# Tile 1's last quad behind the first products, and small work of VectorE moved to ScalarE

## What was changed

In `ORDER`, q13 moves from in front of g0 to behind g0 and m00, tile 0's first moves. The eviction of q12 moves from VectorE to ScalarE. ScalarE makes the selectors 3 to 10, clears three of the four parts of `pairs`, and writes the padding of tile 1, all of which VectorE did; ScalarE copies zeros where VectorE used memsets. The moves of tile 0 are cut after ScalarE's 12th piece, not its 14th. Three semaphores carry the split.

```diff
-    q12 q13 g0 m00 l0 m01 g1 m10 q20 ...
+    q12 g0 m00 q13 l0 m01 g1 m10 q20 ...
...
-QUADS_BY_DVE = ("q12", "q20", "q22", "q30", "q31", "q32", "q33")
+QUADS_BY_DVE = ("q20", "q22", "q30", "q31", "q32", "q33")
...
-CUTS = {0: (20, 14), 1: (10, 10)}
+CUTS = {0: (20, 12), 1: (10, 10)}
...
             def gram(t):
                 wait_turns(pe, last_turn(t) if t else turn("onehot", 0, FULL - 1))
-                if t:
-                    pe.wait_ge(s_pad, t)
+                if t < 2:
+                    pe.wait_ge(s_padA, t + 1)
                 else:
-                    pe.wait_ge(s_pad0, 1)
+                    pe.wait_ge(s_pad, t - 1)
...
                 if k > AHEAD:
-                    pe.wait_ge(s_sel, 2)
+                    pe.wait_ge(s_selA, 1)
...
         # VectorE
-            selectors(AHEAD + 1, ONEHOT)
-            clear(0, PAIR_CHUNKS // 2)
...
                 if step == "gram" and t == 0:
-                    pad(1)
-                    clear(PAIR_CHUNKS // 2, PAIR_CHUNKS)
-                    dve.wait_ge(s_clear, PAIR_CHUNKS)
+                    clear(CLEARS, PAIR_CHUNKS)
+                    dve.wait_ge(s_clear, PAIR_CHUNKS - CLEARS)
+                    dve.wait_ge(s_clearA, CLEARS)
...
         # ScalarE
+            def pad(t):
+                nc.scalar.copy(embT[:, t * P:(t + 1) * P, NF:SLOT],
+                               zeros[:, 0:P].unsqueeze(2).to_broadcast([P, P, SLOT - NF])).then_inc(s_padA, 1)
+
+            def clear(first, end):
+                for c in range(first, end):
+                    nc.scalar.copy(pairs[:, c, :], zeros[:]).then_inc(s_clearA, 1)
...
             less(0)
             high_parts(0)
             less(1)
+            act.wait_ge(s_ident, 1)
+            selectors(nc.scalar.copy, AHEAD + 1, ONEHOT, s_selA)
             high_parts(0, 1)
             less(2)
+            clear(0, 1)
             high_parts(1)
             high_parts(1, 1)
+            clear(1, CLEARS)
...
+                if step == "gram" and t == 0:
+                    pad(1)
```

More of the change, by code:

```diff
@@ L47 @@
 FILLS = 3
+CLEARS = 3
 ONEHOT_TABLES = [f for f in range(NTAB) if VOCAB[f] == TROWS][:ONEHOT]
@@ L120 @@
     o0 o1 o2 q00 o3 q01 o4 r0 o5 q02 o6 q03 o7 q10 o8 q11 o9
-    q12 q13 g0 m00 l0 m01 g1 m10 q20 q21 m11 q22 a00 a01 a02 q23 a03 g2 m2 b0 q30 a10 a11 a12 a13 c0 q31 b1 q32
+    q12 g0 m00 q13 l0 m01 g1 m10 q20 q21 m11 q22 a00 a01 a02 q23 a03 g2 m2 b0 q30 a10 a11 a12 a13 c0 q31 b1 q32
     a20 a21 q33 c1 g3 m3 a22 a23 zt b2 f3 zh z1 z2 c2
@@ L290, in build @@
         s_lastquad = sem("s_lastquad")
-        s_pad0 = sem("s_pad0")
+        s_padA = sem("s_padA")
+        s_selA = sem("s_selA")
+        s_clearA = sem("s_clearA")
         s_rest = sem("s_rest")
@@ L640, in move_turned, with selectors @@
             copy(dst, src).then_inc(done, 1)
+        def selectors(copy, first, end, done):
+            copy(sel[:, first:end, :],
+                 ident[:, first:end].unsqueeze(2).to_broadcast([P, end - first, TP])).then_inc(done, 1)
         def move_last_slots(copy):
@@ L713, in _ @@
             dve.wait_ge(s_ident, 1)
[L714 to L718, removed]
+            selectors(nc.vector.tensor_copy, 0, AHEAD + 1, s_sel)
             dve.wait_ge(s_idrow, 16)
@@ L795, in _ @@
             nc.scalar.copy(scratch[:], zeros[:, 0:1])
-            nc.scalar.copy(embT[:, 0:P, NF:SLOT], zeros[:, 0:P].unsqueeze(2).to_broadcast([P, P, SLOT - NF])).then_inc(s_pad0, 1)
+            def pad(t):
[4 more added lines that the diff above has]
+                    nc.scalar.copy(pairs[:, c, :], zeros[:]).then_inc(s_clearA, 1)
+            pad(0)
             def less(k):
@@ L851, in _ @@
                     if t == 0:
-                        act.wait_ge(s_clear, PAIR_CHUNKS)
+                        act.wait_ge(s_clear, PAIR_CHUNKS - CLEARS)
+                        act.wait_ge(s_clearA, CLEARS)
                     if t == LAST:
```

## The computation

```python
e = jnp.stack([tbl_f[ids[:, f]] for f in range(26)], axis=1)      # [512, 26, 128]
all_emb = jnp.concatenate([bottom[:, None, :], e], axis=1)        # [512, 27, 128]
gram = jnp.einsum('bfd,bgd->bfg', all_emb, all_emb)
z = gram[:, triu_i, triu_j]                                       # 351 pairs
h = jnp.concatenate([z, bottom], axis=1)
h = jnp.maximum(h @ W_top1 + b_top1, 0.0)                         # 512
h = jnp.maximum(h @ W_top2 + b_top2, 0.0)                         # 256
y = h @ W_top3
```

## The kernel as it stood

| what | value |
|---|---|
| time, median of 3 runs | 107.86 us (107.77 to 107.87) |
| profiled execution, its own time | 107.88 us |
| span of the profile | 106.1 us |
| TensorE matmul (PE) busy | 97.7 us, 92% |
| VectorE (DVE) busy | 78.2 us, 74% |
| ScalarE (ACT) busy | 71.3 us, 67% |
| GpSimd (POOL) busy | 63.8 us, 60% |
| granted TensorE clock | full in all 40 slices |
| chain that ended last, largest shares | POOL 31%, PE 25%, issue 12%, DVE 12%, ACT 11%, DMA 6% |

### One profiled run, no edit

How to read it: one execution, slowest core, us unless ns; L and a number is a source line. 1 busy time by engine, 2 the same in 40 slices (tenths; PEclk the granted TensorE clock), 3 DMA queues, 4 the chain that set the end, 5 groups by cost and what they waited for, 6 DMA issues and landing times.

```text
span 106.1 us, 2672 instructions
## 1 busy us (share of the span) xinstructions
PE 97.7 (92%) x1034; PEld 83.9 (79%) x1034; DVE 78.2 (74%) x177; ACT 71.3 (67%) x173; POOL 63.8 (60%) x69
## 2 busy tenths in 40 slices
PE   5969999999999999991999989999999979989992
PEld 1338788888888888891999979889997959988991
DVE  5799999999969989989649889904984223885211
ACT  4866599899899896871248769954994232898121
POOL 3777777777787787777777777777777700000000
PEclk9999999999999999999999999999999999999999
DMA  1589999999784973556221227222222100000000
GB/s 29 178 212 241 233 260 230 243 250 215 221 199 113 256 229 53 143 114 185 56 56 49 56 58 240 57 66 56 56 49 53 49 25 6 0 9 0 0 0 1
DMA packets 6087, 12.05 MB, mean 114 GB/s; under 512 B 2040, under 2 KB 3052, under 8 KB 6074
## 3 DMA queue, kind: packets, MB, share of 16 engines
q1 hardware_dynamic: 4068, 7.79, 27.5%
q0 software_dynamic: 1984, 4.07, 16.7%
q10 hardware_dynamic: 22, 0.02, 0.1%
HBM read 11.87 MB, written 0.00 MB: 112 GB/s over the span
## 4 chain that ended last, share of the span: by engine, by line
POOL 31%; PE 25%; issue 12%; DVE 12%; ACT 11%; DMA 6%; DVEq 0%
POOL emb L398 31%; DVE pairs L660 10%; PE all_ps L496 9%; ACT pairs L660 9%; PE all_ps L509 6%; DMA emb<-in_tbl,idx 4%; PE all_ps L537 4%; PE all_ps L439 2%; DMA idx<-in_ids 2%; ACT h L823 2%; PE all_ps L612 2%; PE all_ps L505 1%; DVE embT L709 1%; DVE embT L640 1%; PE all_ps L551 1%
## 5 line engine op out<-in xcount | busy, mean ns | idle before, releaser
L398 POOL DMA_INDIRECT emb<-in_tbl,idx x62 | 63.0, 1016 | 20.1 <-issue 18.6
L446 PE MATMUL all_ps<-pick,hi 125*128 125x512 f32 (+1 forms) x96 | 34.6, 370 | 1.0 <-DVE lo L692 1.0
L448 PE MATMUL all_ps<-pick,lo 125*128 125x512 f32 (+1 forms) x96 | 33.9, 364 | 0.0
L660 DVE COPY pairs<-all_ps 27x128 f32<-27x128 f32 (+10 forms) x86 | 23.0, 267 | 10.4 <-PE all_ps L496 7.8
L687 DVE TENSOR_SCALAR pick<-idb,rowid 125x1024 fp32r<-125x1024 f32 x40 | 29.2, 762 | 1.8 <-PE all_ps L448 1.2
L660 ACT COPY pairs<-all_ps 27x128 f32<-27x128 f32 (+9 forms) x90 | 22.2, 247 | 11.4 <-PE all_ps L496 9.2
L446 PEld LDWEIGHTS all_ps<-pick,hi 125*128 125x128 f32 x96 | 18.1, 188 | 4.5 <-issue 1.5
L640 ACT COPY embT<-all_ps 128x512 f32<-128x512 f32 (+1 forms) x20 | 17.5, 945 | 5.9 <-PE all_ps L448 3.1
L448 PEld LDWEIGHTS all_ps<-pick,lo 125*128 125x128 f32 x96 | 18.1, 189 | 2.7
L509 PE MATMUL all_ps<-pairs,w1p 128*128 128x128 f32 x128 | 16.4, 275 | 0.0
L509 PEld LDWEIGHTS all_ps<-pairs,w1p 128*128 128x128 f32 x128 | 15.3, 192 | 0.0
(11 more groups left out here) (43 smaller groups left out, 53.6 us busy)
## 6 DMA issues: line engine op xcount, KB each, us to landing
raw<-in_tbl SPq DMA_DIRECT2D x10, 448.0 KB
w1p<-in_w_pairs SPq DMA_DIRECT2D x4, 256.0 KB, 3.8
emb<-in_tbl,idx POOLq DMA_INDIRECT x62, 4.1
raw<-in_tbl SPq DMA_DIRECT2D x10, 52.0 KB
w2s<-in_w SPq DMA_DIRECT2D x1, 512.0 KB
raw<-in_tbl SPq DMA_DIRECT2D x2, 224.0 KB
bot<-in_bottom SPq DMA_DIRECT2D x1, 256.0 KB, 9.2
w1b<-in_w_bottom SPq DMA_DIRECT2D x1, 256.0 KB, 3.7
```

The source lines that it names most:

```text
L398: pool.indirect_dma_start(emb[:, t % 2, slot - FIRST_GATHERED, :], None, tables[f], bass.IndirectOffsetOnAxis(ap=idx[:, t, f:f + 1], axis= ...
L446: nc.tensor.matmul(acc, hi[:, k % SPLITS, chunk, :], pick[:, c, half, first:end], start=(c + half == 0), stop=False)
L448: last = nc.tensor.matmul(acc, lo[:, k % SPLITS, chunk, :], pick[:, c, half, first:end], start=False, stop=(chunk == CHUNKS - 1))
L660: copy(dst.rearrange("p g (k m) -> p g k m", k=BANKS)[:, :, banks], src.rearrange("p k m g -> p g k m")[:, :, banks]).then_inc(done, 1)
```

## Expected

The prediction took the gather chain to bound the end, so TensorE's roughly 2 us gained in the middle would become waiting; only 0.1 to 0.3 us off the chain could count, giving 107.70 us, range 107.35 to 107.95.

## Measured

The kernel now needs 1.0% less time.

The changed kernel takes 106.59 us (106.50 to 106.82, four runs) against 107.87 us; the ratio is 0.9895 with a 95% interval of 0.9862 to 0.9929. The profiled execution took 106.82 us with a span of 105.0 us, 1.1 us under the span before.

A forecast was written before the change was run, and what follows sets the result against it.

The forecast's parts named there:

- the path: All 62 gathers, issued by GpSimd from 2.9 to 83.5 us: a second chain, not shortened by the new order, holding the end.
- the filled wait in the middle: TensorE before tile 1's last quad: products fill 2.13 us without work, start near 48.1, not 50.5; little reaches the end.
- One size in the middle: Tile 1's products on TensorE: start near 56.3 instead of 58.14, about 2 us off there.
- 0.1 to 0.3 us may come back: First gather issue, 1.74 us against typically 0.96: VectorE's selector and clearing work leaves, returning 0.1 to 0.3 us.
- The way to a slower time that I had named: GpSimd's issues: VectorE's shifted work slows six gathers by 0.07 us each, giving 108.3 us; slower had chance 0.10.
- the cost on ScalarE: ScalarE's early waits: the work put there delays the first tables by some 0.2 us, which the slack absorbs.

## Review

### Why the prediction was right about the path and wrong about the time

**The gain is the gather chain's, and the main cause is one VectorE copy.** GpSimd issues 62 gathers back to back, and the last one sets when the last quad can be transposed, 20 us before the end: in every trace that quad starts 0.09 us after the last gather has landed. The change let the last gather be issued at 82.54 instead of 83.51 us, and the time fell from 107.87 to 106.59. With the early work alone moved to ScalarE (selectors and clears) the kernel took 106.49 us; with the selectors alone back on VectorE the changed kernel took 107.28 us, 0.7 us of a gain of 1.3. That copy runs for 0.66 us while GpSimd issues its first gather: the issue takes 1.75 us with it and 1.17 without. The second takes 1.14 and 0.95: it then starts late enough to meet VectorE's first comparison. With two memsets, 1.03 us together, put back in that place and the selectors still on ScalarE, the first issue takes 1.18 us and the kernel 106.64.

The Trainium skill, "SBUF — State Buffer", section "Who interferes with whom", states that a copy or cast of VectorE can run in a mode that takes the ports it shares with GpSimd, and that a VectorE instruction with at most one SBUF input outside those modes does not contend with GpSimd. The copy (0.58 us on the issue) and the memsets (1.18 against 1.17 us) agree with it, though no run shows the ports themselves. The same section of the Trainium skill says that whoever starts first gets the ports for the whole instruction. The profile shows the gather beginning 0.11 us ahead of the copy (2.93 against 3.04) and still being stretched, so by that rule the start of a gather's row is not yet the moment that counts.

**Right: the filled wait in the middle is worth nothing at the end.** I forecast that the products of tile 0, put ahead of the quad that waited, would start near 48.1 instead of 50.5, and that the time saved would become waiting at later gathers. With the order alone changed they started at 48.09, the last gather was issued at 83.46, the last quad ran at 86.09 as before, and the kernel took 107.86 us. The 2.13 us of idle time that looked like TensorE's cost was a wait on the same gather chain: with the early work alone moved, the gather in question is issued 1.40 us earlier and lands after 2.6 instead of 4.2 us, and the wait is gone in the old order as well. One size in the middle was off, without effect at the end: tile 1's products started at 57.00, not near 56.3.

**Wrong: the term "0.1 to 0.3 us may come back" from VectorE's early work.** This is the step that failed. I forecast 107.70 us (107.35 to 107.95), with 0.1 to 0.3 us off the gather chain once VectorE no longer copies selectors and clears beside the first issues. It was the right term and was mis-sized: the last gather is issued 0.97 us earlier. The forecast had before it a first issue of 1.74 us against a typical 0.96, and gave no reason for counting so little of that excess of 0.78. In fact the first issue lost 0.57 us and the second 0.19; the third gather starts 0.69 us earlier. The way to a slower time that I had named, shifted work of VectorE slowing the issues, did not come: the 62 issues took 61.9 us together, against 63.0.

**Not foreseen, and only partly explained: a second saving later.** Of the 0.69 us at the third gather 0.41 is left at the 20th. Between the 20th and the 31st gather the chain needs 15.31 us before (28.98 to 44.29) and 14.49 after (28.57 to 43.06). Two issues stalled there before, each beside a comparison of VectorE:

```profile
30.07 0.76 DVE L687 TENSOR_SCALAR pick<-idb,rowid 125x1024 fp32r<-125x1024 f32 x1 [0.88 <-PE all_ps L448]
...
30.31 1.33 POOL L398 DMA_INDIRECT emb<-in_tbl,idx  x1 [0.31 <-issue]
...
38.32 0.75 DVE L687 TENSOR_SCALAR pick<-idb,rowid 125x1024 fp32r<-125x1024 f32 x1 [0.32 <-PE all_ps L448]
...
38.46 1.43 POOL L398 DMA_INDIRECT emb<-in_tbl,idx  x1 [0.30 <-issue]
```

Both issues end 0.82 us after that comparison does (30.83 and 39.07), as almost every issue that begins beside one does in these traces (last section); these two began early in their comparison and so had longest to wait. With the order alone changed they stalled as well (1.33 and 1.44). With the selectors or the clears off VectorE, or both, the same two issues took 0.96 to 1.02. That is why the selectors' copy explains 0.7 us and not all: with it back, the last gather came at 83.10, still 0.41 us before the original's. These two stalls are seen only where VectorE does both pieces of early work; with the early work alone moved, and with either piece put back, a single issue of 1.39 us stands later, at the 35th or 36th gather. So what a stall is can be read from the rows, but how work at 3 us decides where the gathers meet the comparisons at 30 us was not isolated. Of the 11 executions of the kernel before that are counted here, one took 106.93 us and the others 107.65 to 108.02; there is no trace of that one, so whether its stalls were missing is open.

**Right, and harmless: the cost on ScalarE.** I allowed 0.2 us of delay for the first tables. VectorE's subtraction for the second table starts at 11.03 instead of 10.79 (10.80 with the order alone changed), and the first products at 48.33 instead of 48.09 with the order alone. That 0.24 us vanishes ahead of the last quad, where TensorE still waits 0.52 us. (The first comparison starts at 5.28 instead of 5.19, but it does so with the order alone as well; the moved work on ScalarE begins only at 6.53.)

### What to carry to other kernels

When a queue of indirect gathers runs back to back and its last transfer sets the end, count every wait for a gathered row as part of that one chain, however far from the end it is; filling such a wait with other work only moves it. Then look for what stretches single issues, the first ones included: compare the longest issue with the median, see what VectorE runs beside it, and move its SBUF copies to ScalarE, where the copy took 1.04 us here and delayed nothing that reached the end. Memsets beside an issue did no harm here.

### What the runs showed of the hardware that I had not expected

An issue that begins beside VectorE's work on the one-hot tables ends a fixed time after it. In the traces of the six kernels, leaving out each kernel's first gather, 195 issues begin while a comparison or subtraction of VectorE runs, and 188 of them end 0.80 to 0.84 us after that instruction ends. Of the other 171 issues, which begin with VectorE idle, clearing or copying out of PSUM, 168 take 0.94 to 0.97 us; the remaining three are the second gather of the three traced kernels with the selectors' copy on VectorE (1.14).

So the gathers keep step with VectorE while it works on these tables. Every third gather and every second subtraction of VectorE, in the kernel before:

```profile
11.98 1.02 POOL L398 DMA_INDIRECT emb<-in_tbl,idx  x1 [0.30 <-issue]
...
12.11 0.67 DVE L692 TENSOR_TENSOR lo<-raw,hi 125x512 fp32r<-125x512 f32 x1
...
15.89 1.03 POOL L398 DMA_INDIRECT emb<-in_tbl,idx  x1 [0.30 <-issue]
...
16.03 0.67 DVE L692 TENSOR_TENSOR lo<-raw,hi 125x512 fp32r<-125x512 f32 x1
...
19.81 1.02 POOL L398 DMA_INDIRECT emb<-in_tbl,idx  x1 [0.30 <-issue]
...
19.94 0.67 DVE L692 TENSOR_TENSOR lo<-raw,hi 125x512 fp32r<-125x512 f32 x1
```

Both advance by 3.91 to 3.92 us, so a gather takes 1.31 us there, against 1.25 us late in the kernel (66.01 to 83.51 for 14 gathers). A lead is not handed on one to one: the changed kernel's 0.69 us at the third gather is 0.46 to 0.53 from the ninth to the 18th, and 0.97 to 1.00 from the 37th on.
